# Embedding bags by counted one-hots: second half of a table over 255 bags with its lo sums first, and another order of the prologue and of the first layer

### What does this kernel compute?

```python
r_idx: (512, 16, 20) int32 in [0, 12500);  emb: (16, 12500, 64) f32
pooled = jax.vmap(lambda w, i: w[i].mean(axis=1), in_axes=(0, 1), out_axes=1)(emb, idx)
cat = pooled.reshape(B, -1)          # 512 x 1024
h = jax.nn.relu(cat @ W0 + b0)       # 1024 -> 512
h = jax.nn.relu(h @ W1 + b1)         # 512 -> 256
out = h @ W2 + b2                    # 256 -> 1
return out[:, 0]
```

### What was edited?

- The second half of a table leaves out its first word of three bags: `BAGS` is (258, 255).
- A second half runs its seven lo pieces first, then the first count burst, then hi/mid pieces 0 to 2, 3 and 4, and 5 and 6 with the two other bursts between them. `piece_used` is counted by the hi/mid pieces instead of the lo ones.
- In the prologue one of the two index loads goes to ACT's DMA queue, the second part of `onehot_h` is made before the first part of `onehot_q`, and the copies of the counts of the very first half are shared out differently (`FIRST_KEEPS`).
- At the end both turns of gathered bags stand before the first layer, gathered table pair 0 before the turn of the split bags, pair 1 after it, and dense group `TU - 1` last. DVE makes `gathered_sum` before it sums the last slot.

```diff
+    WORDS = ((0, X), (1, X))
+    BAGS = tuple(F * (x1 - x0) for x0, x1 in WORDS)
     KEEPS = ((0, 2, 3, 4, 5, 6, 8), (1, 7))
+    FIRST_KEEPS = ((0, 2, 3, 5, 6, 8), (1, 4, 7))
...
-            load_indices(0, INDEX_PARTS[0][1] * J, idx_landed)
+            load_indices(0, INDEX_PARTS[0][1] * J, idx_landed, (0,))
             sp.dma_start(idx_in[:], bags[:, TG0 * J:T * J].rearrange("(n p) c -> p n c", p=P)).then_inc(gather_idx_landed, 16)
...
                 compare(onehot_h, index_h, CH, 0, 0, 0, FIRST).then_inc(first_onehot_h_made, 1)
+                compare(onehot_h, index_h, CH, 0, 0, FIRST, YP // 2).then_inc(onehot_h_made, 1)
                 compare(onehot_q, index_q, P, 0, 0, 0, FIRST).then_inc(first_onehot_q_made, 1)
-                compare(onehot_h, index_h, CH, 0, 0, FIRST, YP // 2).then_inc(onehot_h_made, 1)
...
-            for g in slot_sums_in(NH):
-                sum_slot(g)
-
             for c in range(C):
                 dve.wait_ge(bags_turned, c + 1)
                 nc.vector.tensor_scalar(gathered_sum[:, c, :], ps_turned[c][:, 0:B], 1.0 / J, None,
                                         ALU.mult).then_inc(bags_kept, 1)
+            for g in slot_sums_in(NH):
+                sum_slot(g)
...
         def _(act):
+            nc.scalar.dma_start(idx_y[64:P, :, 0:INDEX_PARTS[0][1] * J],
...
-            for s in range(BANKS):
-                keep(0, 0, s)
+            for s in range(BANKS + 1):
+                keep_first(s)
             split(0, 0)
...
                     for c in range(PC):
-                        nc.tensor.matmul(ps_sum[hb][:, 0:BH], hi_mid[:, k, c, :, :].rearrange("p a d -> p (a d)"),
-                                         count_bytes[hb][:, k * PC + c, 0:F, :],
-                                         start=(k == 0 and c == 0), stop=False)
+                        last = nc.tensor.matmul(ps_sum[hb][:, 0:BAGS[hb]], hi_mid[:, k, c, :, :].rearrange("p a d -> p (a d)"),
+                                         count_bytes[hb][:, k * PC + c, 0:F, WORDS[hb][0]:WORDS[hb][1]],
+                                         start=(hb == 0 and k == 0 and c == 0),
+                                                stop=(hb == 1 and k == NP - 1 and c == PC - 1))
+                    if hb == 1:
+                        last.then_inc(piece_used, 1)
...
+                elif hb == 1:
+
+                    for k in range(NP):
+                        sum_lo(k)
+                    count_burst(0)
+                    for k in (0, 1, 2):
+                        sum_hi_mid(k)
+                    count_burst(1)
+                    for k in (3, 4):
+                        sum_hi_mid(k)
+                    count_burst(2)
+                    for k in (5, 6):
+                        sum_hi_mid(k)
...
-            turn_bags(0)
+            for c in range(C):
+                turn_bags(c)
             pe.wait_ge(w0_landed, 16 * 3)
             for m in range(M0):
                 for t in range(TU - 1):
                     first_layer(m, w0_dense[:, t, :], dense_bags(t), t == 0, False)
-            turn_bags(1)
+
+            def gathered_tables(c):
+                pe.wait_ge(bags_kept, c + 1)
+                for m in range(M0):
+                    first_layer(m, w0_gathered[:, c, :], gathered_sum[:, c, :], False, False)
+
+            gathered_tables(0)
             if XB > 0:
                 turn_split_bags()
+            gathered_tables(1)
+
             pe.wait_ge(half_kept, NH + 2)
-            pe.wait_ge(bags_kept, 1)
-            for m in range(M0):
-                first_layer(m, w0_gathered[:, 0, :], gathered_sum[:, 0, :], False, False)
-
             pe.wait_ge(bags_kept, C + (XB > 0))
             for m in range(M0):
-                first_layer(m, w0_dense[:, TU - 1, :], dense_bags(TU - 1), False, False)
-                first_layer(m, w0_gathered[:, 1, :], gathered_sum[:, 1, :], False, True).then_inc(h0_summed, 1)
+                first_layer(m, w0_dense[:, TU - 1, :], dense_bags(TU - 1), False, True).then_inc(h0_summed, 1)
```

More of the change, by code:

```diff
@@ L58, in embedding_bags_mlp @@
     BH = F * X
+    WORDS = ((0, X), (1, X))
+    BAGS = tuple(F * (x1 - x0) for x0, x1 in WORDS)
     HALF_AT = (0, B - BH)
+    assert BAGS[0] >= HALF_AT[1] + F * WORDS[1][0]
     SHARED = 64 * 2 * F
@@ L96, in embedding_bags_mlp, with ys_of, steps_of @@
     assert len(GATHERED) == NG
+    def ys_of(t, hb):
+        return Y
+    def steps_of(t, hb):
+        return -(-ys_of(t, hb) // BS)
     def slot_sums_in(u):
@@ L185, in count_bank, with pair_kept @@
             return ps_count[s % BANKS]
-        def pair_kept(hb, s):
-            n = min(BS, Y - s * BS)
+        def pair_kept(t, hb, s):
+            n = min(BS, ys_of(t, hb) - s * BS)
             return (counts[hb][:, :, 2 * s * BS:2 * (s * BS + n)].rearrange("p h (y g) -> p h y g", g=2),
@@ L235, in embedding_bags_mlp @@
         counted = sem("counted")
+        first_kept = [sem("first_kept_act"), sem("first_kept_dve")]
         kept = [sem("kept_act"), sem("kept_dve")]
@@ L260, in _, with load_indices @@
             bags = r_idx.rearrange("b t j -> b (t j)")
-            def load_indices(c0, c1, landed):
-                for h in range(2):
+            def load_indices(c0, c1, landed, parts):
+                for h in parts:
                     sp.dma_start(idx_y[64 * h:64 * h + 64, :, c0:c1],
@@ L265, in load_indices @@
                                  ).then_inc(landed, 16)
-            load_indices(0, INDEX_PARTS[0][1] * J, idx_landed)
+            load_indices(0, INDEX_PARTS[0][1] * J, idx_landed, (0,))
             sp.dma_start(idx_in[:], bags[:, TG0 * J:T * J].rearrange("(n p) c -> p n c", p=P)).then_inc(gather_idx_landed, 16)
-            load_indices(INDEX_PARTS[0][1] * J, TD * J, late_idx_landed)
+            load_indices(INDEX_PARTS[0][1] * J, TD * J, late_idx_landed, (0, 1))
             def load_piece(t, k):
@@ L432, in first_one_hots, with keep_first @@
                 compare(onehot_h, index_h, CH, 0, 0, 0, FIRST).then_inc(first_onehot_h_made, 1)
+                compare(onehot_h, index_h, CH, 0, 0, FIRST, YP // 2).then_inc(onehot_h_made, 1)
                 compare(onehot_q, index_q, P, 0, 0, 0, FIRST).then_inc(first_onehot_q_made, 1)
-                compare(onehot_h, index_h, CH, 0, 0, FIRST, YP // 2).then_inc(onehot_h_made, 1)
                 compare(onehot_q, index_q, P, 0, 0, FIRST, YP // 2).then_inc(onehot_q_made, 1)
+            def keep_first(s):
+                if s not in FIRST_KEEPS[1]:
+                    return
+                dve.wait_ge(counted, s + 1)
+                dst, src = pair_kept(0, 0, s)
+                nc.vector.tensor_copy(dst, src).then_inc(first_kept[1], 1)
             def keep(t, hb, s):
-                if s not in KEEPS[1]:
+                if s not in KEEPS[1] or s >= steps_of(t, hb):
                     return
                 dve.wait_ge(counted, (2 * t + hb) * STEPS + s + 1)
-                dst, src = pair_kept(hb, s)
+                dst, src = pair_kept(t, hb, s)
                 nc.vector.tensor_copy(dst, src).then_inc(kept[1], 1)
@@ L450, in keep_sum @@
                     dve.wait_ge(half_kept, 2 * t + hb + 2)
-                at = (t - TU * upper) * B + HALF_AT[hb]
+                at = (t - TU * upper) * B + HALF_AT[hb] + F * WORDS[hb][0]
+                bh = BAGS[hb]
                 where = slice(D * upper, D * upper + D)
-                dst = dense_sum[where, at:at + BH]
+                dst = dense_sum[where, at:at + bh]
                 nc.vector.scalar_tensor_tensor(out=dst.rearrange("p (x f) -> p f x", f=F),
-                                               in0=ps_sum[hb][0:D, 0:BH].rearrange("p (f x) -> p f x", f=F),
+                                               in0=ps_sum[hb][0:D, 0:bh].rearrange("p (f x) -> p f x", f=F),
                                                scalar=F8E3_ONE / J,
-                                               in1=part_sum[D:P, hb, :].rearrange("p (f x) -> p f x", f=F),
+                                               in1=part_sum[D:P, hb, 0:bh].rearrange("p (f x) -> p f x", f=F),
                                                op0=ALU.mult, op1=ALU.add
@@ L545, in _ @@
         def _(act):
+            nc.scalar.dma_start(idx_y[64:P, :, 0:INDEX_PARTS[0][1] * J],
+                                r_idx.rearrange("b t j -> b (t j)")[B - SHARED:B, 0:INDEX_PARTS[0][1] * J]
+                                .rearrange("(y r) c -> y r c", r=R6)).then_inc(idx_landed, 16)
             act.sem_inc(half_kept, 2)
@@ L594, in split, with keep_first @@
                                      ACT.Copy).then_inc(mid_made, 1)
+            def keep_first(s):
+                if s not in FIRST_KEEPS[0]:
+                    return
+                act.wait_ge(counted, s + 1)
+                dst, src = pair_kept(0, 0, s)
+                nc.scalar.activation(dst, src, ACT.Copy).then_inc(first_kept[0], 1)
             def keep(t, hb, s):
```

(34 more changed lines are left out.)

### What does the profiler show before the change?

One profiled execution on the slowest core, in us unless ns is written; L12 is line 12 of the kernel. 1 busy time (PEld: TensorE's weight loads), 2 busy tenths in 40 slices (PEclk: granted clock), 3 DMA queues, 4 the chain that ended last, 5 costly groups with the idle time before them and its releaser, 6 DMA issues.

```text
span 536.5 us, 16100 instructions
## 1 busy us (share of the span) xinstructions
PE 511.0 (95%) x6614; PEld 405.9 (76%) x6614; DVE 437.0 (81%) x606; ACT 393.7 (73%) x395; POOL 397.1 (74%) x376
## 2 busy tenths in 40 slices
PE   1689999999999999999999999999999999999988
PEld 0467888888878888888888888888888888877442
DVE  6797999999999899999799999799999799783020
ACT  5796987887788887787887787887787887680012
POOL 6777777777777787777777777777787777777700
PEclk9999999999999999999999999999999999999999
DMA  7334424423334334333333333333333334275100
GB/s 217 93 94 128 130 59 128 126 64 126 95 95 127 97 90 128 94 90 125 94 90 125 95 89 127 94 90 125 93 91 126 95 88 128 66 190 116 27 5 0
DMA packets 28457, 54.45 MB, mean 101 GB/s; under 512 B 9603, under 2 KB 10883, under 8 KB 28420
## 3 DMA queue, kind: packets, MB, share of 16 engines
q1 hardware_dynamic: 16900, 42.11, 25.5%
q0 software_dynamic: 11520, 11.82, 11.0%
HBM read 53.90 MB, written 0.00 MB: 100 GB/s over the span
## 4 chain that ended last, share of the span: by engine, by line
POOL 73%; issue 20%; PE 4%; DMA 1%; DVE 1%; SPq 0%; POOLq 0%; ACT 0%
POOL rows L332 73%; PE ps_count L864 2%; PE ps_sum L892 1%; DMA idx_in<-in_r_idx 1%; DMA rows<-in_L_rec_emb,idx_rows 0%; DVE split_rows L483 0%; POOL idx_rows L323 0%; PE ps_count L898 0%; SPq L263 0%; POOLq L103 0%; ACT y L696 0%; DVE gathered_sum L536 0%; POOLq L330 0%
## 5 line engine op out<-in xcount | busy, mean ns | idle before, releaser
L332 POOL DMA_INDIRECT rows<-in_L_rec_emb,idx_rows x360 | 393.5, 1093 | 109.6 <-issue 109.4
L773 PE MATMUL ps_sum<-counts,hi_mid 128*128 128x258 fp8e3 x2254 | 277.7, 281 | 4.4 <-DVE counts L443 1.6
L773 PEld LDWEIGHTS ps_sum<-counts,hi_mid 128*128 128x128 bf16 x2254 | 215.2, 97 | 60.3 <-issue 10.2
L602 ACT ACTIVATE counts<-ps_count 128x980 int32<-128x980 f32 (+1 forms) x161 | 142.6, 951 | 26.0 <-PE ps_count L739 25.4
L783 PE MATMUL ps_sum<-counts,lo 128*64 128x258 fp8e3 x2254 | 142.1, 280 | 0.0
L783 PEld LDWEIGHTS ps_sum<-counts,lo 128*64 128x64 bf16 x2254 | 123.1, 108 | 10.3 <-issue 1.4
L583 ACT ACTIVATE onehot_h<-onehot_h,worth 128x4312 bf16<-128x4312 bf16 x22 | 85.6, 3889 | 37.0 <-DVE onehot_h L411 37.0
L405 DVE TENSOR_TENSOR lo<-rest 128x448 bf16<-128x448 f32 x168 | 99.8, 634 | 2.9
L593 ACT ACTIVATE hi_mid<-rest 128x896 bf16<-128x896 bf16 x84 | 80.2, 955 | 24.9 <-DVE rest L399 24.9
L399 DVE TENSOR_TENSOR rest<-values 128x448 f32<-128x448 f32 x168 | 97.4, 619 | 0.5
L590 ACT ACTIVATE hi_mid<-values 128x896 bf16<-128x896 bf16 x84 | 79.8, 950 | 0.3
(11 more groups left out here) (43 smaller groups left out, 65.3 us busy)
## 6 DMA issues: line engine op xcount, KB each, us to landing
values<-in_L_rec_emb SPq DMA_DIRECT2D x84, 448.0 KB, 3.7
rows<-in_L_rec_emb,idx_rows POOLq DMA_INDIRECT x360
counts<-in_L_rec_W SPq DMA_DIRECT2D x2, 768.0 KB, 10.2
idx_y<-in_r_idx SPq DMA_DIRECT2D x2, 300.0 KB, 4.5
w<-in_L_rec_W SPq DMA_DIRECT2D x1, 512.0 KB
counts<-in_L_rec_W SPq DMA_DIRECT2D x1, 512.0 KB, 12.8
idx_in<-in_r_idx SPq DMA_DIRECT2D x1, 200.0 KB, 3.2
idx_y<-in_r_idx SPq DMA_DIRECT2D x2, 60.0 KB, 2.7
```

The costliest lines, as they stand in the source:

```text
L332: nc.gpsimd.indirect_dma_start(rows[:, g % SLOTS, j, :], None, emb_rows, bass.IndirectOffsetOnAxis(ap=idx_rows[:, t - TG0, n, j:j + 1].bit ...
L602: nc.scalar.activation(dst, src, ACT.Copy).then_inc(kept[0], 1)
L773: nc.tensor.matmul(ps_sum[hb][:, 0:BH], hi_mid[:, k, c, :, :].rearrange("p a d -> p (a d)"), count_bytes[hb][:, k * PC + c, 0:F, :], start ...
```

### What were the times without the change?

| what | value |
|---|---|
| median of 3 runs | 539.68 us |
| the profiled execution: its own time / span in the trace | 538.3 / 536.5 us |
| PE, DVE, ACT, POOL busy | 95%, 81%, 73%, 74% |
| PE: hi/mid sums (L773) | 277.7 us, 2254 matmuls |
| PE: lo sums (L783) | 142.1 us, 2254 matmuls |
| PE: counts (L739) | 61.1 us, 1978 matmuls |
| POOL: indirect DMAs (L332) | 393.5 us busy, 109.6 us idle ahead of them |
| chain that ended last | POOL 73%, issue 20%, PE 4% |

### Faster or slower?

New time over old: 0.9957, so close to no change.

The changed kernel took 537.0 us (median of 20 runs, 534.63 to 540.56) against 539.67 us before (20 runs, 537.86 to 540.11). The ratio is 0.9957, 95% interval 0.9941 to 0.9973: 2.3 us faster by the ratio (the two medians lie 2.7 us apart), about half of the 4.7 us that were forecast. The changed kernel's runs lie further apart than those of before.

A forecast was written before the change was run, and what follows sets the result against it. Two chains, POOL's gather and PE, were taken to reach the end almost together, so PE's savings before the turn alone are lost. Terms: 3.7 plus 0.6, 4.3 us, perhaps 0.3 more; forecast 535.0 us, between 533.2 and 537.0.

The forecast's parts named there:

- The tail: From the split bags' turn to the second layer: 0.43 us of turn plus 16 instructions instead of 11.07 us, 3.7 us less.
- a quieter end: At the kernel's end: perhaps 0.3 us more on top of the 4.3 us sum.
- PE comes about 2 us early and waits for the gather: At the turn of the split bags: PE about 2 us early, much of its second-half gain buying nothing.
- The forecast's own terms: Before the turn: PE has 3.4 us more to do, against 2.1 us of waits there and its earlier savings.
- the 4.3 summed up: Whole kernel: 3.7 us from the shorter end plus some 0.6 us from POOL starting sooner.
- Three columns for 2.0 us: Second halves' sums: three columns fewer save 1.25 ns each, over 147 passes and 11 halves 2.0 us.
- The prologue for 1 to 1.5 us: Kernel start: the prologue's new order should give PE 1 to 1.5 us.
- The waits at the ends of the halves for about 1 us: Ends of halves: the earlier last burst should save PE about 1 us of waits.
- the forecast's three terms: PE's savings before the tail: columns 2.0 us, prologue 1 to 1.5 us, waits at halves' ends about 1 us.
- The gather 0.6 us sooner: POOL's start: earlier load of the gather's indices moves the whole POOL chain some 0.6 us sooner.
- The rival for slower: Second halves: `piece_used` 3.7 us later; 0.8 us hold-ups in 11 halves lose 8.8 us, about 542 us; slower 0.03.

### Why was the forecast half right?

**The main cause.** The end of this kernel hangs on the gather: POOL's 360 indirect DMAs, which wait for almost nothing (one wait of 0.3 us for DVE in the changed kernel). DVE sums the gathered slots in its order, and at slot 15, about 460 us in, it has to wait for the rows: 1.9 to 4.9 us in all seven profiles that sum this slot there. With the new order of the first layer the five profiles end 73.3 to 73.5 us after the start of that sum, with the old order the two end 75.9 us after it. So only the new tail, which does eight first-layer instructions before the last slot's bags are turned instead of behind them, shortened the kernel: alone it took 535.94 us (ratio 0.9932, 0.9911 to 0.9953), and everything else without it took 539.08 us (ratio 1.0001, 0.9980 to 1.0022), against 537.0 for the whole.

**The tail: right in kind, its size reckoned for a PE that is on time.** The forecast took 24 first-layer instructions after the turn of the split bags down to 16 and counted 3.7 us. The path from the turn to the second layer did shrink from 11.07 to 7.55 us, 3.5 us. But the turn itself began 0.85 us later (515.10 in place of 514.25), because PE was now the late one, by 1.1 us. That leaves 2.67 us in the profile. The 0.3 us that a quieter end might give did not come: DVE's sum of the last slot took 2.34 us in place of 2.29.

**The step that failed: "PE comes about 2 us early and waits for the gather".** PE's lead was summed up over the prologue and the halves and carried to the tail as if nothing stood between. DVE's waits for gathered rows stand between. The trace of before had the sign, a wait of 2.0 us of DVE for rows at slot 15, and the forecast left it out. With the new tail alone, without the new prologue and second halves, PE was 1.1 us late at the last slot; with everything it was 1.1 us late too, so of the lead nothing arrived. The forecast's own terms, 3.4 us more to do before the turn against 2.1 us of waits, give 1.3 us late for a PE without any lead. This late turn is 1.45 us of the 1.6 that the profile's 2.67 us lack to the 4.3 summed up: 1.1 us of PE, the rest a gather that came sooner by less than forecast. DVE reached slot 12 3.9 us ahead of before, waited 2.35 us, PE lost 1.96 us in the next count burst, and its granted clock fell to 0.54, the 1.2 GHz level, for some 3 us; 84 sums took 11.65 us instead of 10.28. At slot 15 the lead was 0.16 us. With the four slots summed one half later PE kept its lead, idled only 0.43 us between 40 and 488 us, and then stood 6.44 us before the last slot; the clock was at 0.52 for the next 6.8 us, and the kernel took 538.98 us. So an early PE was worth nothing in either case; of that kernel's profile it has to be said that its gather also ended 2.1 us later, and why isn't known.

The Trainium skill, page "TensorE: Matmul & The Clock Gate", section "HAM oscillation — how this bites in real kernels", says that a wait for data lets the clock drop and that the next matmuls then start cold. The trace with the later sums agrees (6.44 us idle, then 0.52). The changed kernel shows it behind much shorter waits, of 1.01, 0.47 and 0.48 us with a few small matmuls in between. But the same waits ahead of the same matmuls (1.08, 0.48 and 0.49 us) near slot 15 left its clock at 1.00, so when a short wait costs clock is open.

**Three columns for 2.0 us: missed, they gave nothing.** The forecast took 0.417 ns a column off each sum. A run of 42 hi/mid sums takes 5.17 us over 255 bags and 5.16 over 258; the lo sums follow each other in 58.5 and 58.4 ns. Columns do set the pace below 255: with fewer bags in the sums it was 115.5 ns at 249 columns, 105.3 at 225 and 72.1 at 150, against 118.6 at 258. So the forecast's slope was about right, and only the first three columns gave nothing. Why was not found.

**The prologue for 1 to 1.5 us: right at 36 us, by luck, and worth nothing at the end.** The first sums began 2.5 us earlier, 18.96 in place of 21.45. Then PE waited 1.19 and 0.90 us, its granted clock fell to 0.50, and 28 sums took 5.01 us in place of 3.5; the lead was 1.1 us behind them. This fall stands in three of the five profiles with the new prologue and in none of the three with the old.

**The waits at the ends of the halves for about 1 us: right.** PE idled 0.32 us between 40 and 380 us in place of 1.42. Its lead had grown to 3.9 us at 360 us, near the 4 to 4.5 us that the forecast's three terms make, but only 2.2 us of it come from two of them: 1.1 us of prologue and 1.1 of waits. The rest lies in the halves and in no term: a table without any wait took 40.11 us in place of 40.35, at the same pace of a sum. What in the new order gives that was not taken apart. Slots 12 and 15 took the lead but for 0.16 us.

**The gather 0.6 us sooner: it shrank on the way.** POOL's `idx_rows` operations, which make the gather's row numbers, began 0.56 us earlier (4.82 in place of 5.38), the first indirect DMA 0.20 us and the last 0.29 us. This start isn't steady in any case. In four of the eight profiles the indices landed so late that POOL's five `idx_rows` operations began at 5.89 us or later; they then ran beside DVE's one-hots and took 6.2 to 6.3 us in place of 2.0 to 2.3 (a fifth began at 5.42 and took 4.3). That happened with the prologue of before too, so the new one isn't shown to cause it. The Trainium skill, page "SBUF — State Buffer", section "Who interferes with whom", says that a two-input `tensor_tensor` of VectorE with both inputs in SBUF contends with a GpSimd instruction that reads SBUF; the trace agrees as far as it goes, 6.30 us beside `TENSOR_TENSOR` rows. How far a late start moves slot 15 is not settled: the four late starts (12.4 to 13.0 us) had it at 459.6, 461.5 and 463.7, and one had it moved.

**The rival for slower, `piece_used` of piece 3 coming later: it cost nothing.** ACT waited 4.0 us in all for pieces to be free, and PE idled 0.43 us over 448 us once four slots were summed later.

**What stays open** is the spread. The changed kernel ran from 534.63 to 540.56 us, the tail alone, in only 6 runs, from 535.72 to 536.27. Both the prologue and the second halves were put back singly without the spread closing for certain (536.11 to 538.88 and 535.52 to 537.91). Falls of the granted clock are not all of it, as the last seven runs had none. From one profile with the new tail to another the span moves with the start of slot 15's sum (459.61 to 463.71, spans 532.9 to 537.1), so the spread of these lies in when that slot's rows land; what moves the landing was not found. Nor was it tested whether DVE sets the gather's pace: in the changed kernel 215 of POOL's DMAs fall in the 300 us from 100 to 400, 1.4 us each, and in the tail, where DVE does little, they follow each other in 1.25 us.

### What carries over to other kernels?

When two chains meet more than once, a lead of one is worth nothing beyond the next meeting: list every place where the fast engine consumes the slow one's product, not only the last, and ask which pins the end. Here the gain came from work moved out of the path behind the last meeting, and nothing ahead of it counted. Before pricing columns or elements off an instruction, look for two sizes of it in a trace, since the first three columns of 258 gave nothing here and the next six 3.4 ns.

### What did the hardware show that was not expected?

- PE's granted clock fell to 0.54 behind waits of only 1.01, 0.47 and 0.48 us with 26 small count matmuls among them; the 84 sums around it lost 1.4 us. Waits of 1.08, 0.48 and 0.49 us ahead of the same matmuls, two tables on, left it at 1.00. Behind 6.44 us of idle time it was 0.52 for 6.8 us, and the first-layer instructions in that stretch lost 2.1 us (5.81 in place of 3.70).
- A sum's pace was the same at 258 and at 255 columns (a run of 42 in 5.16 and 5.17 us, 118.6 ns a sum), 115.5 ns at 249, and then fell unevenly to 72.1 at 150, by 0.44 ns a column from 255 on.
- Five small integer operations of POOL took 2.0 us in one execution and 6.3 in another, by whether they began before DVE's one-hot compares or beside them.
